# First and last graph of a two-layer graph attention kernel: another order and other banks

### What is the reference?

```python
# layer 0
h = x @ W_fc.T ; f1 = h @ a1 ; f2 = h @ a2
s = leaky_relu(f1[:, :, None] + f2[:, None, :], 0.2)
attn = softmax(where(adj == 0, -1e9, s))
x = layernorm(x + elu(attn @ x))
# layer 1, 8 heads of 32
q, k, v = x @ Wq.T, x @ Wk.T, x @ Wv.T
attn = softmax(where(adj != 0, q @ k.T / sqrt(32), -inf))
c = attn @ v
gate = sigmoid(concat([c, x]) @ Wg.T + bg)
x = layernorm(gate * x + (1 - gate) * c)
```

### Which lines change?

Tables of their own replace the common ones for some work of the first, second, last but one and last graph. `due` takes such tables in `ends`.

- Start: the two small constant loads are issued by ScalarE and not by SyncE. Of graph 0, VectorE makes both halves of the mask and all of `mask_z`, the bias and the `leaky` steps at ticks -160 to -153, where `node_terms(1, 0)` stands at tick -152. `project_qk` of graph 0 takes its four first parts in the order 0, 2, 1, 3, ahead of `turn_f2` of graph 1. Of the first two heads' pack DMAs, two of four are issued by ScalarE.
- End: graph 14 turns `y` at ticks 242 and 243 and has its statistics at 246 and 250 (before: 259, 261 and 261), and `apply` at 283 and 284. Graph 15's `gate_x` stands at 112, 120, 133, 141 (before: 172 to 199) and uses the banks `misc[0]` and `ps_s[1]`, its second `turn_recip` uses `ps_s[0]` at tick 139 (before: 155). `gate_parts`, the gated product, the sum and the turns of `y` go by halves of the features; the last `apply` is split between ScalarE and VectorE, and the last store is two DMAs of 256 KB.

```diff
+FIRST_MASK_Z = (-158, -157, -156, -155)
+FIRST_MASK_BACK = (-160,)
+FIRST_LEAKY = (-155, -153, -153, -153)
+FIRST_BIAS = (-154,)
+FIRST_PROJECT_QK = (-45, -43, -44, -42, -19, -14, -10, -6)
+SECOND_MASK_FRONT = (-228,)
+SECOND_TURN_F2 = (-168,)
+LAST_BUT_ONE_TURN_Y = (242, 243)
+LAST_BUT_ONE_STATS_2 = (246, 250)
+LAST_BUT_ONE_APPLY = (283, 284)
+LAST_ATTEND_V = (54, 55, 55, 55, 104, 104, 104, 104, 118, 122, 129, 129, 140, 140, 140, 140)
+LAST_TURN_RECIP = (102, 139)
+LAST_GATE_X = (112, 120, 133, 141)
+LAST_GATE_C = (122, 142, 143, 144)
+LAST_GATE_PARTS = (150, 182)
...
-def due(table, tick, graphs):
+def due(table, tick, graphs, ends=()):
     for n, first in enumerate(table):
         g, rest = divmod(tick - first, PER)
-        if rest == 0 and 0 <= g < graphs:
+        if rest == 0 and 0 <= g < graphs and all(g != own for own, _ in ends):
             yield g, n
+    for g, own in ends:
+        for n, first in enumerate(own):
+            if tick == first + PER * g:
+                yield g, n
...
+        def rows_bank(g, half):
+            return misc[BANK_ROWS[half]] if g < B - 1 or half == 0 else ps_s[0]
+        def gate_bank(g, oh):
+            if g < B - 1:
+                return misc[BANK_GATE[oh]]
+            return (misc[BANK_ROWS[0]], ps_s[1])[oh]
+        def by_scalar(g, h, part):
+            return g == 0 and h < 2 and part >= 2
...
-            sp.dma_start(fc_in, w_fc).then_inc(consts_in, 16)
-            sp.dma_start(attn_in[:], w_attn).then_inc(consts_in, 16)
...
+                    sp.wait_ge(applied_back, 2)
+                    sp.dma_start(dst[:, 2:4], y_out[:, 2:4]).then_inc(stored, 16)
+                    sp.wait_ge(applied, NT * g + 2)
+                    sp.dma_start(dst[:, 0:2], y_out[:, 0:2]).then_inc(stored, 16)
...
+                if g == B - 1 and half == 1:
+                    pe.wait_ge(s_exp, U * g + U - 1)
...
+                if g == B - 1 and n == 0:
+                    pe.wait_ge(rec_copied, 2 * g + 1)
+                elif g == B - 1 and n == 2:
+                    pe.wait_ge(s_exp, U * g + U)
...
+            def turn_last_y(g):
+                for kt in range(KT):
+                    pe.wait_ge(y2_done, g + kt + 1)
+                    if kt == 0:
+                        pe.wait_ge(applied, NT * g)
+                    for t in range(NT):
+                        last = turn(misc[BANK_Y[t // 2]][:, t % 2 * H + kt * P:t % 2 * H + kt * P + P],
+                                    summ[:, kt, t * P:t * P + P], ident[:])
+                        if kt == KT - 1 and t % 2 == 1:
+                            last.then_inc(y_turned, 1)
...
+            def gate_last(g):
+                for oh in range(KT):
+                    dve.wait_ge(tanh_done, 2 * g + oh + 1)
+                    dve.wait_ge(ds_done, 2 * g + 2 * oh + 1)
+                    vec.scalar_tensor_tensor(diff[:, oh], th[:, oh], 3.0, diff[:, oh], ALU.add, ALU.mult).then_inc(u_done, 1)
+                    dve.wait_ge(u_done, g + oh + 1)
+                    dve.wait_ge(ds_done, 2 * g + 2 * oh + 2)
+                    vec.tensor_tensor(summ[:, oh], summ[:, oh], diff[:, oh], ALU.add).then_inc(y2_done, 1)
+            def apply_back(g):
+                dve.wait_ge(rstd2, 4 * g + 2)
+                dve.wait_ge(stored, 16 * g)
+                for t in (2, 3):
+                    vec.tensor_scalar(y_out[:, t], misc[BANK_Y[1]][:, t % 2 * H:t % 2 * H + H], mean_var[:, 1, t, 0:1],
+                                      rstd[:, 1, t:t + 1], ALU.subtract, ALU.mult).then_inc(applied_back, 1)
...
+            act.dma_start(fc_in, w_fc).then_inc(consts_in, 16)
+            act.dma_start(attn_in[:], w_attn).then_inc(consts_in, 16)
...
+            def pack_first():
+                act.wait_ge(qk_lo, 2)
+                for h in range(NH):
+                    for part in range(PARTS):
+                        if by_scalar(0, h, part):
+                            act.dma_start(*pack_ends(h, part)).then_inc(packed[h], 16)
...
+            def last_gate_parts(g, half):
+                pool.wait_ge(c_done, 2 * g + half + 1)
+                pool.wait_ge(y2_done, g)
+                gp.tensor_tensor(diff[:, half], x1_t[:, g % 2, half], c_t[:, half], ALU.subtract).then_inc(ds_done, 1)
+                pool.wait_ge(y_turned, 2 * g)
+                gp.tensor_scalar(summ[:, half], c_t[:, half], 4.0, 0.0, ALU.mult, ALU.add).then_inc(ds_done, 1)
```

More of the change, by code:

```diff
@@ L275, in two_layer_gat, with pack_ends @@
         applied = sem("applied")
+        applied_back = sem("applied_back")
         block = ctx.enter_context(nc.Block())
+        def pack_ends(h, part):
+            half, j = h // HPH, h % HPH
+            q_lo, k_lo = part // 2, part % 2
+            first, second = 4 * half + q_lo, 4 * half + 2 + k_lo
+            return (qk_pack[part * DK:part * DK + DK, h].bitcast(F32),
+                    stage[j * DK:j * DK + DK, first:second + 1:second - first].bitcast(F32))
+        def rows_bank(g, half):
[6 more added lines that the diff above has]
+            return g == 0 and h < 2 and part >= 2
         @block.sync
         def _(sp):
-            sp.dma_start(fc_in, w_fc).then_inc(consts_in, 16)
-            sp.dma_start(attn_in[:], w_attn).then_inc(consts_in, 16)
             def load_x(g):
@@ L308, in pack_head @@
                 wait(sp, s_mm, U * (g - 1) + (2 * half + 1) * Q + 2 * j + 2)
-                rows = slice(j * DK, j * DK + DK)
                 for part in range(PARTS):
[L311 to L314, removed]
+                    if not by_scalar(g, h, part):
+                        sp.dma_start(*pack_ends(h, part)).then_inc(packed[h], 16)
             def store(g):
-                sp.wait_ge(applied, NT * (g + 1))
                 dst = out[bass.ds(g, 1)].rearrange("g (t p) i -> p (g t) i", p=P)
-                sp.dma_start(dst, y_out[:]).then_inc(stored, 16)
+                if g < B - 1:
+                    sp.wait_ge(applied, NT * (g + 1))
+                    sp.dma_start(dst, y_out[:]).then_inc(stored, 16)
+                else:
+                    sp.wait_ge(applied_back, 2)
+                    sp.dma_start(dst[:, 2:4], y_out[:, 2:4]).then_inc(stored, 16)
+                    sp.wait_ge(applied, NT * g + 2)
+                    sp.dma_start(dst[:, 0:2], y_out[:, 0:2]).then_inc(stored, 16)
             for tick in TICKS:
@@ L334, in _ @@
                     store(g)
-            sp.wait_ge(stored, 16 * B)
+            sp.wait_ge(stored, 16 * (B + 1))
         @block.tensor
@@ L346, in _ @@
             last.then_inc(wf_mm, 1)
+            pe.wait_ge(ident_in, 16)
             def split_mm(dst, pairs, start=True, stop=True):
@@ L391, in turn_f2 @@
                 if g == 0:
-                    pe.wait_ge(ident_in, 16)
                     pe.wait_ge(wf_done, 1)
@@ L401, in turn_recip @@
                 pe.wait_ge(rec_wide, 2 * g + half + 1)
[L402 to L410, removed]
+                if g == B - 1 and half == 1:
+                    pe.wait_ge(s_exp, U * g + U - 1)
+                else:
+                    if half == 0:
                         if g + 1 < B:
-                            wait(pe, v_done, 2 * (g + 1) + 2)
+                            wait(pe, qk_lo, 4 * (g + 1) + 1)
                         else:
-                            wait(pe, applied, 4 * (g - 1) + 2)
+                            wait(pe, v_done, 2 * g + 1)
+                    if half == 1:
+                        if g + 2 < B:
+                            wait(pe, z_copied, 4 * (g + 2) + 2)
+                        else:
+                            if g + 1 < B:
+                                wait(pe, v_done, 2 * (g + 1) + 2)
+                            else:
+                                wait(pe, applied, 4 * (g - 1) + 2)
                 for qt in range(NT):
-                    last = turn(misc[BANK_ROWS[half]][:, qt * P:qt * P + P],
+                    last = turn(rows_bank(g, half)[:, qt * P:qt * P + P],
                                 s_wide[:, qt].rearrange("p j d -> p (j d)"), ident[:])
@@ L474, in gate_x @@
                 oh, kt = divmod(n, 2)
[L475 to L480, removed]
-                        else:
[L482 to L487, removed]
+                if g == B - 1 and n == 0:
+                    pe.wait_ge(rec_copied, 2 * g + 1)
+                elif g == B - 1 and n == 2:
+                    pe.wait_ge(s_exp, U * g + U)
+                else:
+                    if n == 0:
+                        if g + 2 < B:
+                            wait(pe, z_copied, 4 * (g + 2) + 4)
+                        else:
+                            if g >= 1:
+                                wait(pe, applied, 4 * (g - 1) + 4)
+                            else:
+                                wait(pe, x1_copied, 2 * (g + 1) + 2)
+                    if n == 2:
+                        if g + 2 < B:
+                            wait(pe, h_done, 4 * (g + 2) + 4)
+                        else:
```

(62 more changed lines are left out.)

### Where does the old version spend its time?

The page is one execution under the profiler, slowest core; times in us unless marked ns, Lnnn a source line. Parts: engine busy times, 40 slices in busy tenths (PEclk is TensorE's granted clock), DMA queues, the critical chain, the costliest instruction groups (busy, mean ns, idle before and its releaser), DMA issues. The chain is left out here.

```text
span 985.5 us, 21397 instructions
## 1 busy us (share of the span) xinstructions
PE 928.6 (94%) x6916; PEld 715.4 (73%) x6916; DVE 864.5 (88%) x2365; ACT 788.3 (80%) x1906; POOL 282.8 (29%) x306
## 2 busy tenths in 40 slices
PE   1689999999999999999999999999999999999994
PEld 1566876878777687877768787777878777787662
DVE  5589989899998989999898999989999998988762
ACT  1368887988889798888979888897988889798782
POOL 1312124231512423151242315224231522420202
PEclk9799999999999999999999999999999999999998
DMA  5072803634245363424536242453624245342501
GB/s 182 25 180 57 209 28 87 171 71 125 66 110 146 86 172 69 129 62 111 148 87 172 66 123 70 108 151 87 172 65 125 70 104 134 87 108 65 130 1 44
DMA packets 64061, 103.48 MB, mean 105 GB/s; under 512 B 9264, under 2 KB 27088, under 8 KB 63952
## 3 DMA queue, kind: packets, MB, share of 16 engines
q1 hardware_dynamic: 63952, 102.11, 41.3%
HBM read 26.58 MB, written 8.39 MB: 35 GB/s over the span
## 5 line engine op out<-in xcount | busy, mean ns | idle before, releaser
L833 ACT ACTIVATE probs<-ps_s,s_min 128x512 f32<-128x512 f32 x512 | 360.1, 703 | 112.7 <-DVE s_min L627 100.6
L627 DVE CUSTOM_DVE_ANT_0 ps_s<-ps_s,mask_add 128x512 f32<-128x512 f32 x512 | 354.2, 695 | 61.1 <-PE ps_s L358 58.9
L369 PE MATMUL ps_t<-ident,probs 128*128 128x128 f32 x2048 | 310.1, 274 | 2.1 <-DVE probs_t L617 0.5
L369 PEld LDWEIGHTS ps_t<-ident,probs 128*128 128x128 f32 x2048 | 247.0, 140 | 84.3 <-issue 38.2
L358 PE MATMUL ps_s<-qk_pack 128*128 128x512 f32 x512 | 254.1, 497 | 5.8 <-DMA qk_pack<-stage 3.1
L824 ACT COPY probs_t<-ps_t 128x512 f32<-128x512 f32 x368 | 220.1, 598 | 1.2 <-PE ps_t L369 1.2
L358 PEld LDWEIGHTS ps_s<-qk_pack 128*128 128x128 f32 x512 | 96.5, 189 | 51.3 <-ACT probs L833 25.4
L468 PE MATMUL misc<-x_in,z_t 128*128 128x256 f32 x512 | 127.5, 384 | 0.0
L384 PE MATMUL ps_c<-probs_t,v 128*32 128x256 f32 x2048 | 123.8, 382 | 0.2 <-ACT probs_t L824 0.2
L963 POOL TENSOR_TENSOR diff<-x_t,c_t 128x1024 f32<-128x1024 f32 x16 | 38.0, 2378 | 253.8 <-DVE c_t L635 253.8
L833 ACT ACTIVATION_READ_ACCUMULATOR probs<-ps_s,s_min 128x1 f32 x512 | 107.4, 210 | 0.0
(11 more groups left out here) (78 smaller groups left out, 1384.0 us busy)
## 6 DMA issues: line engine op xcount, KB each, us to landing
qk_pack<-stage SPq DMA_DIRECT2D x512, 128.0 KB, 2.8
adj_in<-adj SPq DMA_DIRECT2D x16, 1024.0 KB, 7.3
x_in<-x SPq DMA_DIRECT2D x16, 512.0 KB, 3.9
out<-y_out SPq DMA_DIRECT2D x16, 512.0 KB, 3.2
probs_t<-wq_t SPq DMA_DIRECT2D x1, 256.0 KB, 6.1
probs_t<-wk_t SPq DMA_DIRECT2D x1, 256.0 KB, 6.4
probs_t<-wv_t SPq DMA_DIRECT2D x1, 256.0 KB, 6.7
probs_t<-wg_t SPq DMA_DIRECT2D x1, 256.0 KB, 5.9
```

Source lines behind the costliest of these rows:

```text
L369: last = turn(ps_t[u % 2][:, kt * P:kt * P + P], probs[:, u % 2, kt * P:kt * P + P], ident[:])
L627: vec.tensor_tensor_reduce(ps_s[u % 2][:], ps_s[u % 2][:], mask_add[:, g % 2, qt], -SCALE, BIG, ALU.add, ALU.min, s_min[:, u:u + 1]).then_ ...
L833: fun(probs[:, u % 2], ps_s[u % 2][:], ACT.Exp, bias=s_min[:, u:u + 1], scale=-1.0, accum_out=s_sum[:, h, qt:qt + 1]).then_inc(s_exp, 1)
```

### How long did it take before?

| | us |
|---|---|
| median of 3 runs | 988.21 (988.05 to 988.6) |
| the profiled execution, its own time | 987.33 |
| its span in the trace | 985.5 |
| TensorE busy | 928.6 (94%) |
| VectorE busy | 864.5 (88%) |
| ScalarE busy | 788.3 (80%) |
| GpSimd busy | 282.8 (29%) |

### What was predicted before the run?

TensorE was taken to set the middle's pace, chains of dependent steps both ends. From 988.2 us, 8.7 off at the start and 8 at the end gave 971.5 us, 8 in 10 between 967.0 and 977.0.

### What happened to the run time?

The edit saved 1.3% of the run time.

| | before | changed |
|---|---|---|
| median, us | 988.3 (988.05 to 988.6, 4 runs) | 975.66 (974.21 to 975.74, 4 runs) |
| ratio to before | | 0.9869 (95%: 0.9851 to 0.9886) |
| the profiled execution, us | 987.33 | 975.63 |
| its span, us | 985.5 | 973.8 |

A forecast was written before the change was run, and what follows sets the result against it.

The forecast's parts named there:

- both terms: The gains forecast at the kernel's two ends: 8.7 us at the start and 8 us at the end.
- The mask waits for the adjacency alone and the exponents start 7.3 us earlier: Start, graph 0: adjacency lands near 10, mask to bias takes 5.2 us, exponents start near 15.2, 7.3 us earlier.
- The new order of the projections brings 0.7 us: Start, before the first scores: reordered projections bring the staged halves perhaps 0.7 us sooner.
- ScalarE's issues save about 1 us: Start, pack DMAs before the first scores: issuing some from ScalarE saves about 1 us.
- The start's sum: Start: earlier exponents, reordered projections and ScalarE's issues together gain 8.5 to 9 us, entered as 8.7.
- The last attention ends about 1 us later: End: 3.4 us of TensorE work enters gaps of some 2.6 us, so the last attention ends near 964.
- From there 13.5 us to the end: End, from the last attention near 964: last c through store, ending near 977.5, 8 us earlier.
- The way to the other side: Last graph: drawn-in work holds up TensorE's fixed order for more than both ends give, 990 us; slower: 0.02.

### Why was the prediction right on the way and the range, and too high in both terms?

**The main cause.** The kernel became 12.6 us faster (988.3 to 975.66) because two chains at its ends became shorter; the middle, where TensorE is busy for nine tenths or more of every slice, only hands the start's gain on. Laid over each other by their 512 exponents (ScalarE's, one for each unit of each graph), the profiled executions show the changed kernel some 6.0 us ahead from number 12 to number 508, and 5.6 more come behind that: from exponent 508 to the end of the span it takes 25.8 us for 31.4. The largest piece is the order at the start. With graph 0's mask put back behind graph 1's node terms, VectorE waited 2.84 us for graph 1's x, the kernel took 979.67 us, and by its trace 4.5 of the 6.05 us were gone. At the end, by the traces, giving the last gate the banks and order of before, which put it behind the apply of the graph before, cost 2.8 us (the kernel took 977.56 us, in a profiled execution whose start was 0.66 us further ahead), and computing that gate in one piece and not by halves 1.5 us (977.82 us).

**"The mask waits for the adjacency alone and the exponents start 7.3 us earlier": right in kind, 5.94 in size.** "Alone" was wrong. In the changed kernel the adjacency had landed at 8.62, and the mask began at 10.80, not near 10, behind graph 0's own node terms: the constants that these need came from ScalarE's queue, and TensorE's first product stood at 5.20 and not at 2.88. Issuing the constants from SyncE again didn't help: the node terms then ended near 8.5, but the adjacency, issued 0.9 us later, landed at 10.57, and the mask began at 10.60. From its start to the end of the bias it took 5.7 us for the 5.2 forecast. Beside GpSimd's additions a leaky step of VectorE took 1.03 us, elsewhere 0.69; that GpSimd causes it is only argued.

**"The new order of the projections brings 0.7 us": its size stays open.** The lead did grow, from 5.94 us at the first exponent to 6.66 at TensorE's first projection, but that stretch lies ahead of the projections, and the sum had no term for it. It arose at a step of graph 0's first normalisation, which took VectorE 1.56 us while GpSimd made graph 1's mask beside it, and 0.73 in the changed kernel, where that mask was made at 17.18 (the kernel before, then the changed one):

```profile
40.48 1.56 DVE L738 TENSOR_SCALAR hx<-ey,mean_var,rstd 128x256 f32<-128x256 f32 x2 [1.10 <-POOL rstd L931]
40.53 3.65 POOL L957 TENSOR_SCALAR mask_add<-adj_in 128x1024 bf16<-128x1024 int32 x1
...
34.81 0.73 DVE L811 TENSOR_SCALAR hx<-ey,mean_var,rstd 128x256 f32<-128x256 f32 x2 [1.17 <-POOL rstd L1019]
```

From the first projection to the second staged half the lead fell to 6.51 us, though the four turns for graph 1 (0.70 us, 46.69 to 47.39) no longer stood in between. TensorE's clock rose 4.0 us behind the first projection in the kernel before and 5.3 us behind it in the changed one, and the stretch took 6.71 and 6.86 us. In two executions of kernels with the same start up to there, in which the clock rose 3.15 us behind it, it took 5.94 and 5.86. No run put this order back alone.

**"ScalarE's issues save about 1 us" of the pack DMAs: this step failed.** The sum took a shorter queue of issues for a shorter way to the first scores. From the last staged half to the scores the split took 5.15 us; all on SyncE 4.43, before 4.42. The issue time was saved, 1.25 us of it: the last DMA that the first head needs was issued 0.79 us behind the first, all on SyncE 2.04. But it was 4.33 us under way and not 2.34. The DMA share was 0.98 during the last 2 us of that wait, and by then transfers of the second head, issued from both engines, ran beside those of the first, which alone were needed; that they took their room is argued from this. The Trainium skill, "DMA: Bandwidth & Descriptors", section "Issuing engines are not separate DMA queues", says that DMAs from several engines run on the same 16 DMA engines and interleave, and that issuing from more than one saves issue time alone. By that rule no more than issue time could be won; the trace agrees, and it shows 2.0 us of transit lost against the 1.25 won. The start's sum is thus 5.94 + 0.72 - 0.15 - 0.73 = 5.78 at the first scores, 6.0 to 6.05 once the units run evenly, for 8.7 forecast.

**"The last attention ends about 1 us later": 2.7.** This step failed too. Gaps of 2.6 us between 953 and 963 were counted as room for 3.4 us of TensorE work. In that stretch the pauses of 0.2 us and more between weight loads do sum to 2.65 us, but the matmuls, whose ends the profile models, ran through most of them and were busy for 9.36 of the 10 us: by this measure there was room for 0.64. The stretch, and then that from the start of exponent 506 of 512 to the end of the last attention, before and in the changed kernel (columns: stretch, its length, busy us and count of PE, PEld, DVE, ACT and POOL, granted clock, DMA share, GB/s):

```profile
953.00:963.00 10.00, 9.36 (x100) 5.87 (x99) 6.19 (x20) 6.67 (x17) 0.73 (x2) 1.00 0.01 2
951.84:963.25 11.41, 10.52 (x105) 6.39 (x103) 7.03 (x23) 7.83 (x19) 0.98 (x2) 1.00 0.01 1
945.79:959.87 14.08, 13.40 (x121) 8.54 (x119) 7.10 (x23) 9.76 (x23) 3.45 (x6) 1.00 0.01 3
```

The matmuls' busy time grew by 2.9 us and the stretch by 2.7: only 0.2 us of idle time was filled. Pauses of the weight loads remain between the new pieces as well (0.41, 0.36, 0.41 and 0.24 us between 950.1 and 953.2). With the drawn-in work put back behind the units, nothing was stretched among them, and from exponent 508 to the end it took 26.2 us for 25.8: the whole drawing-in is worth 0.4 us. What the prediction took for the effect of the new order is that of the new banks, which take the gate out from behind graph 14's apply: of the 2.8 us that order and banks give together, 2.4 remain for them.

**"From there 13.5 us to the end": 14.0, before 22.2.** These terms held, 0.5 us short: the gate's c part, two tanh with halves trailing, statistics, GpSimd, half an apply and the store. So the end gave 22.20 - 13.96 us less 2.67, that is 5.57, for the 8 forecast.

**The way to the other side**, a wait in TensorE's order at the last graph that eats both gains, didn't come: the longest wait of TensorE's matmuls for another engine between exponent 506 and the last attention was 0.35 us.

**What stays open** is some 1 us between executions. At the start the same program was 6.05 us ahead in one execution and 7.36 in another, in which only the end was put back. They part where TensorE's granted clock rises in the projections. In all five profiled executions with the split packs and a late rise (11 or 12 of the first twelve matmuls slow) the clock fell again behind the wait for the packs, and in both with an early one (7 or 8 slow) it did not; why the rise comes early or late is not shown.

### What carries over to other kernels?

An engine that works in a fixed order should not have a step for later work, whose load is still under way, in front of a step on the chain that starts everything. At the end of a pipeline look for the bank that the last stage shares with the stage before: free banks, with the order that they allow, were worth 2.4 us, drawing work in among TensorE's last units 0.4. Before you count gaps as room, look at both of TensorE's rows: the weight loads' pauses summed to 2.65 us here and the matmuls' idle time to 0.64, and the second came nearer to what the drawn-in work cost (2.7 us for 2.9 us of it). DMAs that are needed first should stand alone in the queue; a second issuing engine lets those that are needed later run beside them.

### What did the runs show of the hardware?

- After 2.1 us in which TensorE waited for the packs, its granted clock was 0.58 on average from 50.4 to 53.8, and twelve projections took 2.6 us for 1.5 at full clock. With a wait of 1.30 us (all packs on SyncE) it stayed at 1.00. In two other executions waits of 2.04 and 2.10 us were not followed by a fall, so the length of the wait doesn't decide it by itself.
- The rise of the clock inside one and the same row of projections came some 2 us apart in two executions. The Trainium skill, "TensorE: Matmul & The Clock Gate", Part 1, says that one kernel shows different counts of slow matmuls from run to run; the traces here agree: of the first twelve matmuls of the projections all were slow (0.63 us and more) in one execution and seven in the other; the rest took 0.39 to 0.48.
- Two small loads (32 KB and 0.2 KB), issued by ScalarE at 0.72 and 1.21 us while SyncE issued a 512 KB load at 0.72, landed 3.0 and 3.9 us after their issue; issued by SyncE ahead of that load in the kernel before, both took 1.7.
- Two DMA queues at once: a 128 KB pack DMA was 2.3 us under way (median of seven) with all on SyncE's queue, 4.3 (of five) on SyncE's and 3.4 (of four) on ScalarE's with both in use.
